# A fused attention and expert layer: jobs spaced by what their readers need, two jobs for an expert tile, logits in the values' bank, and the first 48 score blocks issued twice

### What does this kernel compute?

```python
xn = layernorm(x)                                   # x: 4 x 1024 x 128, f32
# attention on xn: 8 heads of 16, q, k, v by low-rank factors (rank 32) and a bias
q, k, v = (einsum(einsum(xh, V), U) + b for ...)
attn = softmax(q @ k.T / sqrt(16)); a = attn @ v    # 1024 x 1024 scores for each of 4 x 8 heads
# experts on h = layernorm(xn) * ln_w + ln_b
logits = h @ router_w; e = argmax(logits); w = sigmoid(max(logits))
xe = h * w                                          # only for the token's own expert e of 8
routed = (silu(xe @ gate[e]) * (xe @ up[e])) @ down[e]     # 128 -> 256 -> 128
shared = silu(h @ sh_gate) * (h @ sh_up) @ sh_down
out = x + a + xn + routed + shared
```

### Which lines change?

`place` now finds a step that leaves each job as many steps before the next one as `NEED` says (it took the next free step). The three jobs of a routed tile (yx, gu, ht) become two: "tile" k multiplies tile k-2 by `down`, transposes the hidden rows of tile k-1 and the input of tile k. The logits leave bank 7 for bank 6, eight matmul instructions after each z job. The blocks of the first 48 steps are multiplied a second time into banks 2 and 3, where nothing reads them. The scatters and the gathers stand three steps apart for every two. At the start the factors have a semaphore of their own, the loads of chunks 2 to 7 wait for it, and the first group's pieces are issued from two queues. Projections of chunks 2 and 3 move behind step 0; buffers of the tiles become single.

```diff
+    NEED = {"tile": 2, "gu": 3, "gate": 3, "up": 2, "down": 2, "out": 2, "rank": 2, "q": 2, "k": 2, "x": 1, "v": 1, "z": 2, "nm": 1}
     taken, AT = {}, {}
 
+    def fits(n, kind):
+        return (n not in taken and all(n + d not in taken for d in range(1, NEED[kind]))
+                and all(NEED[taken[n - d][0]] <= d for d in range(1, 4) if n - d in taken))
...
-        while n in taken:
+        while not fits(n, kind):
...
-        place(BPH * (j + 1) + 5, "out", j)
+        place(BPH * (j + 1) + 4, "out", j)
     place(NGAP, "out", NHALF_G - 1)
     for c in range(NCH):
-        place(3 * c - LEAD + 2, "z", c)
-    ROUTE = place(-22, "lg", 0) + 1
+        place(4 * c - LEAD + 2, "z", c)
+    LOGITS = AT["z", NCH - 1] + 3
+    ROUTE = LOGITS + 1
     RANK = place(ROUTE + 8, "rank", 0) + 1
-    TILE0, TILE_STEP = 80, 9.0
-    for k in range(NS + 1):
-        n = place(TILE0 + int(k * TILE_STEP), "yx", k)
+    TILE0, TILE_STEP = 86, 9.1
+    for k in range(NS + 2):
+        n = place(TILE0 + int(k * TILE_STEP), "tile", k)
         if k < NS:
-            n = place(n + 2, "gu", k)
-            place(n + 3, "ht", k)
-    for c, n in zip(range(2, NCH), (-8, 14, 112, 134, 240, 262)):
-        n = place(n, "x", c)
-        n = place(n + 3, "q", c)
-        n = place(n + 3, "k", c)
-        place(max(n + 3, (c // 2 - 1) * 4 * NU // B + 3 if c >= 4 else 0), "v", c)
-    for c in range(NCH):
-        n = 40 + 52 * c
+            place(n + 3, "gu", k)
+    for b, n in zip(range(1, B), (4, 100, 220)):
+        for c in (G * b, G * b + 1):
+            n = place(n, "x", c)
+            n = place(max(n + 2, AT["k", c - 1] + 15 if c % 2 else 0), "q", c)
+            n = place(n + 2, "k", c) + 10
+        for c in (G * b, G * b + 1):
+            place(4 * NU // B * (b - 1) + 3 if b > 1 else AT["k", c] + 2, "v", c)
+    for c, n in zip(range(NCH), (8, 30, 54, 150, 200, 300, 440, 460)):
         for i in range(IC):
-            n = place(n, "gate", c * IC + i) + 4
-            n = place(n, "up", c * IC + i) + 4
+            n = place(n, "gate", c * IC + i) + 3
+            n = place(n, "up", c * IC + i) + 2
         place(n, "down", c)
     IX = {taken[n]: i for i, n in enumerate(sorted(taken))}
 
 
-    LOW_AT = {AT["k", c] + 8: c for c in range(2, NCH)}
-    PARTS_AT = {AT["k", c] + 14: c for c in range(2, NCH)}
-    XN_AT = {max(AT["x", c] - 8, -LEAD + 8 * c): c for c in range(2, NCH)}
+    LOW_AT = {AT["k", c] + 6: c for c in range(2, NCH)}
+    PARTS_AT = {AT["k", c] + 11: c for c in range(2, NCH)}
+    XN_AT = {AT["x", c] - 8: c for c in range(2, NCH)}
...
-    SCATTER = RANK + 18
-    GATHER = AT["yx", NS] + 8
-    ADD = GATHER + NT + 4
+    SCATTER_AT = {RANK + 19 + 3 * t // 2: t for t in range(NT)}
+    GATHER = AT["tile", NS + 1] + 4
+    GATHER_AT = {GATHER + 3 * t // 2: (t + NT - TB) % NT for t in range(NT)}
+    ADD = max(GATHER_AT) + 4
+    assert ADD < NGAP and AT["down", NCH - 1] < ADD
...
-        THR = U2[:, 0:512].rearrange("p (s n) -> p s n", s=2)
-        HR = U2[:, 512:1024].rearrange("p (s n) -> p s n", s=2)
-        HRT = U2[:, 1024:1536].rearrange("p (s n) -> p s n", s=2)
-        XS = U2[:, 2304:2304 + 2 * ROW].rearrange("p (s n) -> p s n", s=2)
-        XET = U2[:, 1792:2048].rearrange("p (s n) -> p s n", s=2)
-        OTM = U2[:, 1536:1792].rearrange("p (t h d) -> p t h d", t=TC, h=HG)
-        YS = U2[:, 2048:2304].rearrange("p (s n) -> p s n", s=2)
+        THR = U2[:, 0:256]
+        HR = U2[:, 256:512]
+        HRT = U2[:, 512:768]
+        XET = U2[:, 768:896]
+        OTM = U2[:, 896:1152].rearrange("p (t h d) -> p t h d", t=TC, h=HG)
+        YS = U2[:, 1152:1408].rearrange("p (s n) -> p s n", s=2)
+        XS = U2[:, 1920:1920 + 2 * ROW].rearrange("p (s n) -> p s n", s=2)
+        XT = (XNT0, U2[:, 1408:1920])
...
+                if c == 2:
+                    sp.wait_ge(f_in, 16 * N_F)
...
-            for piece in range(N_GROUP):
-                load_piece(0, piece)
+            for piece in range(0, N_GROUP, 2):
+                load_piece(sp, 0, piece)
...
-            pool.wait_ge(w_in, 16 * N_W)
+            pool.wait_ge(f_in, 16 * N_F)
...
+            normalize_twice(0)
+            normalize_twice(1)
             o.done(nc.gpsimd.memset(VST[:, :, :, :, :, :], 0.0))
             nc.gpsimd.memset(VST[:, :, :, :, :, DH:DH + 1], 1.0).then_inc(vst_zero, 1)
-            normalize_twice(0)
-            normalize_twice(1)
...
-            residual(0)
-            residual(1)
...
+                if n in (-12, -8):
+                    residual((n + 12) // 4)
...
+                if n in SCATTER_AT:
+                    t = SCATTER_AT[n]
...
+                if n in GATHER_AT:
+                    t = GATHER_AT[n]
+                    if n == GATHER:
                         for s in range(2):
                             pool.wait_ge(ys_out[s], 16 * ((NS + 1 - s) // 2))
                         pool.wait_ge(scat_out, 16 * NT)
-                    t = (t + NT - TB) % NT
...
+            act.wait_ge(pre_out, 16 * 4)
+            for piece in range(1, N_GROUP, 2):
+                load_piece(act, 0, piece)
...
-                if kind == "yx":
-                    if k:
-                        if k >= 3:
-                            act.wait_ge(ys_out[(k - 1) % 2], (k - 1) // 2 * 16)
-                        last = nc.scalar.activation(YS[:, (k - 1) % 2, :], PS[:, 7, 0:D], ACT.Copy)
+                if kind == "tile":
                     if k < NS:
-                        last = nc.scalar.activation(XET[:, k % 2, :], PS[:, 7, D:D + P], ACT.Identity, bias=LNC[:, 1:2],
+                        last = nc.scalar.activation(XET[:, :], PS[:, 7, 3 * P:], ACT.Identity, bias=LNC[:, 1:2],
                                                     scale=LNC[:, 0:1])
+                    if 1 <= k <= NS:
+                        last = nc.scalar.activation(HRT[:, :], PS[:, 7, P:3 * P], ACT.Copy)
+                    if k >= 2:
+                        if k >= 4:
+                            act.wait_ge(ys_out[k % 2], (k // 2 - 1) * 16)
+                        last = nc.scalar.activation(YS[:, k % 2, :], PS[:, 7, 0:D], ACT.Copy)
                     last.then_inc(misc_read, 1)
                 if kind == "gu":
-                    nc.scalar.activation(THR[:, k % 2, :], PS[:, 7, 0:I], ACT.Tanh, scale=XS[:, k % 2, D:D + 1]).then_inc(tile_th, 1)
-                if kind == "ht":
-                    nc.scalar.activation(HRT[:, k % 2, :], PS[:, 7, 0:I], ACT.Copy).then_inc(misc_read, 1)
+                    nc.scalar.activation(THR[:, :], PS[:, 7, 0:I], ACT.Tanh, scale=XS[:, k % 2, D:D + 1]).then_inc(tile_th, 1)
...
+                queries, keys = QS[0:KR, g % NBUF, head, qt * P:(qt + 1) * P], KS[0:KR, g % NBUF, head, kh * CH:(kh + 1) * CH]
+                mm4(PS[:, 4 + kh, :], queries, keys, start=True, stop=True).then_inc(a_ps, 1)
+                if m < LEAD:
+
+                    mm4(PS[:, 2 + kh, :], queries, keys, start=True, stop=True)
+
+            def logits(c):
+                if c == 0:
+                    pe.wait_ge(w_in, 16 * N_W)
+                pe.wait_ge(misc_read, IX["z", c] + 1)
+                for t in range(c * TC, (c + 1) * TC):
+                    last = mm(PS[:, 6, t * E:(t + 1) * E], XFT[:, t * P:(t + 1) * P], RW[:, :], start=True, stop=True)
+                return last
...
-                if kind == "yx":
+                if kind == "tile":
                     if k == 0:
                         pe.wait_ge(w3_in, 16 * N_W3)
                         pe.wait_ge(tile_expert, 1)
                         load_expert(0)
-                    else:
-                        expert = experts.pop(k - 1)
+                    if k >= 2:
+                        expert = experts.pop(k - 2)
                         for i in range(IC):
-                            last = mm(PS[:, 7, 0:D], HRT[:, (k - 1) % 2, i * P:(i + 1) * P], WD[:, expert, i, :],
+                            last = mm(PS[:, 7, 0:D], HRT[:, i * P:(i + 1) * P], WD[:, expert, i, :],
                                       start=(i == 0), stop=(i == IC - 1))
+                    if 1 <= k <= NS:
+                        for i in range(IC):
+                            last = nc.tensor.transpose(PS[:, 7, (1 + i) * P:(2 + i) * P], HR[:, i * P:(i + 1) * P], IDF[:, :])
                     if k < NS:
                         pe.wait_ge(xs_in[k % 2], (k // 2 + 1) * 16)
-                        last = nc.tensor.transpose(PS[:, 7, D:D + P], XS[:, k % 2, 0:D], IDF[:, :])
+                        last = nc.tensor.transpose(PS[:, 7, 3 * P:], XS[:, k % 2, 0:D], IDF[:, :])
                 if kind == "gu":
-                    mm(PS[:, 7, :], XET[:, k % 2, :], WGU[:, experts[k], :], start=True, stop=True).then_inc(misc_ps, 1)
+                    mm(PS[:, 7, :], XET[:, :], WGU[:, experts[k], :], start=True, stop=True).then_inc(misc_ps, 1)
...
-                    if kt == 0 and v:
+                    if v == 0:
```

(105 more changed lines are left out.)

### What does the profiler show before the change?

The page is one execution under the profiler, slowest core; times in us unless marked ns, Lnnn a source line. Parts: engine busy times, 40 slices in busy tenths (PEclk is TensorE's granted clock), DMA queues, the critical chain, the costliest instruction groups (busy, mean ns, idle before and its releaser), DMA issues.

```text
span 736.6 us, 18524 instructions
## 1 busy us (share of the span) xinstructions
PE 588.1 (80%) x7919; PEld 272.7 (37%) x7919; DVE 435.3 (59%) x806; ACT 376.1 (51%) x533; POOL 212.6 (29%) x278
## 2 busy tenths in 40 slices
PE   0638978797987888889789887897898898889575
PEld 0213723434433343344344333433443343335242
DVE  1856279575865555667557554665676567648400
ACT  0402017564663666546446664664464465537454
POOL 3996038771003141100003230200000000005772
PEclk9955559899999999999999999999999999989878
DMA  5283033136000010221110010130120000001114
GB/s 127 87 252 83 1 127 108 45 90 160 21 28 13 9 55 13 73 60 45 50 49 16 14 55 9 56 85 26 34 81 13 15 15 12 13 4 36 52 38 115
DMA packets 44533, 40.23 MB, mean 55 GB/s; under 512 B 7267, under 2 KB 36515, under 8 KB 44451
## 3 DMA queue, kind: packets, MB, share of 16 engines
q1 hardware_dynamic: 39907, 34.64, 16.5%
q0 software_dynamic: 2048, 4.23, 2.0%
q10 hardware_dynamic: 2496, 0.17, 0.3%
HBM read 23.08 MB, written 15.67 MB: 53 GB/s over the span
## 4 chain that ended last, share of the span: by engine, by line
PE 54%; DVE 18%; issue 11%; POOL 9%; ACT 4%; DMA 2%; SPq 1%; ACTq 1%; POOLq 0%
PE PS L827 30%; DVE MXP L668 8%; PE PS L978 8%; PE PS L937 6%; PE PS L931 4%; POOL ZALL L471 3%; POOL slot_x L462 3%; DVE U L779 2%; PE PS L906 2%; DVE U L778 2%; ACT U L541 2%; PE PS L942 1%; DVE HID L788 1%; PE PS L952 1%; PE PS L903 1%
## 5 line engine op out<-in xcount | busy, mean ns | idle before, releaser
L668 DVE TENSOR_REDUCE MXP<-PS 128x1 f32<-128x512 f32 x512 | 341.6, 689 | 236.7 <-PE PS L827 235.2
L541 ACT ACTIVATE U<-PS 128x1024 f32<-128x1024 f32 x256 | 256.6, 1023 | 93.9 <-PE PS L827 93.0
L827 PE MATMUL PS<-KS,QS 96*32 96x512 bf16 x2048 | 216.1, 407 | 26.2 <-DMA KS<-split_scr 13.3
L827 PE MATMUL PS<-QS,KS 99*32 99x512 bf16 x2048 | 160.9, 385 | 3.3 <-ACT U L541 3.2
L978 PE MATMUL PS<-U,VST 128*32 128x256 f32 x2048 | 157.4, 383 | 0.6 <-ACT U L541 0.6
L827 PEld LDWEIGHTS PS<-KS,QS 96*32 96x32 bf16 x2048 | 55.6, 95 | 153.0 <-DVE MXP L668 95.5
L416 POOL TENSOR_TENSOR RES<-RES,U 128x256 f32<-128x256 f32 x16 | 11.6, 728 | 265.1 <-DVE U L804 265.1
L978 PEld LDWEIGHTS PS<-U,VST 128*32 128x32 f32 x2048 | 66.8, 112 | 42.6 <-issue 9.0
L827 PEld LDWEIGHTS PS<-QS,KS 99*32 99x32 bf16 x2048 | 59.2, 98 | 47.6 <-ACT U L541 9.2
L389 POOL CAST NMP<-NMF 128x16 bf16<-128x16 f32 x48 | 9.9, 206 | 152.1 <-DVE NMF L675 150.1
L937 PE MATMUL PS<-WGU,U 128*128 x78 | 44.8, 657 | 6.1 <-DVE U L804 2.2
(11 more groups left out here) (127 smaller groups left out, 531.2 us busy)
## 6 DMA issues: line engine op xcount, KB each, us to landing
QS<-split_scr SPq DMA_DIRECT2D x48, 128.0 KB, 2.8
KS<-split_scr SPq DMA_DIRECT2D x48, 128.0 KB, 3.1
split_scr<-PARTS SPq DMA_DIRECT2D x14, 384.0 KB, 3.2
U<-slot_x SPq DMA_DIRECT2D x39, 65.0 KB, 1.8
slot_y<-U SPq DMA_DIRECT2D x39, 64.0 KB, 1.5
slot_x<-U SPq DMA_DIRECT2D x1, 2275.0 KB, 10.1
RES<-in_x_dram SPq DMA_DIRECT2D x8, 256.0 KB, 5.0
out_dram<-RES SPq DMA_DIRECT2D x3, 512.0 KB, 3.2
```

The lines of the kernel that those rows point to most:

```text
L541: nc.scalar.activation(PR[:, (v % 2) * 2 + hp], PS[:, 2 * hp:2 * hp + 2, :], ACT.Exp, scale=SCALE).then_inc(p_done, 1)
L668: nc.vector.tensor_reduce(MXP[:, i % 2, j // 2, j % 2:j % 2 + 1], PS[:, 4 + j % 2, :], AX.X, ALU.max).then_inc(a_max, 1)
L827: last = mm(dst[cols], lhsT[:, cols], rhs, **flags)
```

### What were the times without the change?

| what | before |
|---|---|
| time, median of 3 | 735.57 us (735.39 to 736.07) |
| the profiled execution | 738.42 us, span 736.6 us |
| mean granted clock of TensorE | 0.928 |
| PE busy | 588.1 us, 80% |
| DVE busy | 435.3 us, 59% (512 row maxima of 689 ns: 341.6 us) |
| ACT busy | 376.1 us, 51% (256 exps of 1023 ns: 256.6 us) |
| POOL busy | 212.6 us, 29% |
| chain of waits | PE 54%, DVE 18%, issue 11%, POOL 9%, ACT 4%, DMA 2% |
| steps -48 to -1 (maxima ahead of the first scores) | 47.1 to 109.6 us |

### Faster or slower?

Run time went down by 12.7%.

| | before | after |
|---|---|---|
| time, median | 735.48 us | 641.85 us |
| ratio | | 0.8726 (95% interval 0.8711 to 0.8741) |
| the profiled execution, its span | 738.42, 736.6 us | 642.04, 640.3 us |
| mean granted clock of TensorE | 0.928 | 0.966 |
| PE busy | 588.1 us | 557.4 us |

The time fell by 93.6 us. Between the two profiled executions it is 96.3 us, because that of before ran 2.9 us above its median. Three moments can be found in both traces: the first block of the row maxima, the first matmul of the scores for the exp, and the last such matmul.

A forecast was written before the change was run, and what follows sets the result against it. It took VectorE's pace to bound the 48 steps, waits on the shared bank's readers to cost the middle, and GpSimd to become the end. 735.6 - 7 - 22 - 22 + 4 = 688.6 us; predicted 689 us, between 666 and 711.

The forecast's parts named there:

- The middle: From 180 to 650 us: spacing jobs by their readers removes about a third of TensorE's 68 us of waits, 22 us.
- The lead: The 48 steps of row maxima: clock rises, logits hide beside maxima, near VectorE's pace plus routing, about 38 us; net 22 us less.
- The start: Before the row maxima: factors no longer wait for the router's weights, twelve loads are halved over two queues; 7 us less.
- The end: TensorE's 11.13 us wait for negated maxima goes, but GpSimd's later gathers and 8.64 us of additions finish last; adds 4 us.

### Why was the prediction right and where it was wrong?

The prediction gave 689 us, between 666 and 711, and the time is 641.85 us: the direction was right, the gain twice what was forecast (93.6 us for 47 us). Below, the lead is the 48 steps of row maxima ahead of the first matmul of the scores for the exp, the middle runs from there to the last such matmul, and the end is the rest.

**The main cause** of the gain is that TensorE waits far less for the readers of the one bank that all jobs share: these waits fell from 67.4 to 20.5 us in the middle, and all of TensorE's idle time there from 97.1 to 30.4 us. The largest single part behind that is the spacing: jobs no longer stand closer in that bank than their readers need. Spacing put alone into the kernel before (three steps behind each tile product and each shared gate) took the time from 735.1 to 697.9 us, and the waits for readers of the bank from 67.4 to 32.7 us. Taken out of the kernel after, it cost 34.0 us, with the same matmuls and the same clock, and TensorE's idle time in the middle doubled from 30.4 to 60.2 us. By the table of jobs, 24 of the 39 tile products before had the next job one or two steps behind them, and none after. Spacing is not the whole, however: the kernel after without it still took 675.9 us, some 59 us less than before.

The trace of before shows the mechanism at one tile product:

```profile
207.03 0.47 ACT L576 ACTIVATE U<-PS,U 128x256 f32<-128x256 f32 x1 [0.93 <-PE PS L937]
207.98 0.41 DVE L778 SCALAR_TENSOR_TENSOR U<-U,PS 128x256 f32<-128x256 f32 x1
208.42 0.48 DVE L779 SCALAR_TENSOR_TENSOR U<-U,PS 128x256 f32<-128x256 f32 x1
...
208.96 1.06 PE L827 MATMUL PS<-XFT,SHGU 128*32 128x512 f32 x8 [1.21 <-DVE U L779]
```

ScalarE's tanh of 0.47 us and two operations of VectorE (0.41 and 0.48 us) read the product in turn. Until the last of them is done, the next job's matmuls stand at the head of TensorE's queue, here for 1.21 us, with scores and values behind them that need nothing from that bank.

The Trainium skill's "Perfetto Trace Analysis", section "Optimizing Tensor Performance", has it that independent groups of matmuls should rotate through different PSUM banks, so that the reads of one overlap the matmuls of the next. The trace agrees: with one bank for all jobs the reads overlap only if other work is ordered between the jobs, and 32 us (taken out of the kernel after) to 39 us (put into the kernel before) of the middle hung on that order.

**The middle, the term that failed.** The prediction had the mechanism right: it read 68 us of waits between 180 and 650 us, mostly on readers of the shared bank. But it took off only "about a third", 22 us. The stretch that answers to it (150 to 560 us) now has 20.8 us of idle time in 410 us, so some 47 us went, over two thirds. No row stood behind the third; the list of waits would have sized it. Over the whole middle 67.4 of the 94.3 us of named waits were for readers of the shared bank, 20.0 us for GpSimd's negated maxima and 6.3 us for row maxima and exps. Of the 67.4 us, 46.9 us went.

The forecast also left out two smaller things. On either side of that stretch the middle had 29 us of idle time, of which the forecast took off only the 11.1 us for the last negated maxima; 9.7 us are left. And TensorE's busy time in the middle fell by 17.2 us. A part of that goes with the clock, which was 0.93 from 109.6 to 180 us and 0.86 from 650 to 725 us, and is now 0.97 from 84.3 to 150 us and 1.00 from there on. Another does not: two jobs for a tile, put alone into the kernel before, took 6.3 us off the busy time at the same mean clock of 0.98.

Three parts of the change, each put alone into the kernel before, shortened the middle by 38.6 us (spacing), 18.6 us (scatters and gathers spread, so that GpSimd is less late with the maxima) and 17.3 us (two jobs for a tile). If they simply added up, that would be 74.5 of the 83.9 us. With the 32.1 us that spacing was worth in the kernel after it is 68.0 us. So between 9 and 16 us of the middle were not isolated; they lie among the new places of the other jobs in the table, the logits' move to the other bank and the projections moved behind step 0.

**The lead, too much.** The prediction took 22 us off the 48 steps, on the argument that with the clock up the stage runs near VectorE's pace, 38 us. The clock did rise, and without the doubled blocks it did not and the lead was 10.4 us longer; that step holds. Its reason was weak, however: the stretch of before that it read as a clock raised by a densely busy TensorE (109 to 113 us, 1.00) has TensorE busy for 2.91 of 4 us, and for 3.63 of 4 us just ahead of it, while it was busy for 22.48 of 26 us from 47 to 73 us, and for all of 73 to 87 us, at 0.50. These rows don't tell which work raises the clock, so that the doubled blocks did was in part luck. And the lead took 47.0 us, only 15.5 us less, since TensorE bounds its first two thirds. Two groups of four steps in the timeline of after (start us, us, engine, line, tiles), and a window over some six such groups (stretch, length, busy of PE, PEld, DVE, ACT, POOL, clock, DMA share, GB/s):

```profile
47.02 0.66 PE L924 MATMUL PS<-IDF,ZALL 128*128 128x128 f32 x4
47.52 0.96 PE L900 MATMUL PS<-RW,XFT 128*128 128x8 f32 x8
...
48.41 1.05 PE L839 MATMUL PS<-KS,QS 96*32 96x512 bf16 x16
48.86 2.49 DVE L681 TENSOR_REDUCE MXP<-PS 128x1 f32<-128x512 f32 x4 [1.23 <-PE PS L839]
...
49.60 1.21 PE L839 MATMUL PS<-KS,QS 96*32 96x512 bf16 x16
50.74 0.66 PE L924 MATMUL PS<-IDF,ZALL 128*128 128x128 f32 x4
```

```profile
44.00:68.00 24.00, 23.10 (x287) 12.62 (x286) 15.46 (x25) 5.44 (x7) 11.17 (x14) 1.00 0.34 74
```

From one transpose to the next, 47.02 to 50.74, are 3.72 us, in which VectorE has 2.49 us of maxima and then waits 1.23 us for TensorE: the transposes, the logits and the doubled blocks stand in one row. From 44 to 68 us TensorE is busy for 23.10 of 24 us and VectorE for 15.46 us. The mis-sized term is the pace of such a group, 3.72 us and not VectorE's 2.8 us. Behind 68 us, where the routing runs, the clock fell to 0.50 once more (from 76 to 80 us).

The Trainium skill's "TensorE: Matmul & The Clock Gate", section "What's actually happening", says that "the default state is throttled, and activity releases the throttle". The trace agrees in part: after the idle 15.8 us ahead of the first block the clock was 0.50, and with the blocks doubled it was 1.00 within 3 to 4 us. But with each block multiplied once TensorE was busy for 9.25 of 10 us and the clock stayed at 0.50, and there the measurement decides: being busy was not enough.

**The start** was right in kind: 7 us forecast, 9.8 us measured to the first block (47.1 to 37.3 us). It was read from the two traces and not isolated.

**The end** was right in kind and near in size. TensorE's wait of 11.1 us for the last negated maxima is gone, and GpSimd became the last to finish. In the kernel after, the chain of waits reaches back only to 627.7 us, so the end is read from the timeline:

```profile
619.58 0.63 PE L970 MATMUL PS<-IDF,OSB 128*128 128x128 f32 x4 [0.81 <-ACT OSB L546]
...
622.89 0.95 POOL L481 DMA_INDIRECT ZALL<-slot_y,DSTI  x1 [0.30 <-issue]
625.52 8.53 POOL L489 TENSOR_TENSOR RES<-RES,ZALL 128x1024 f32<-128x1024 f32 x4 [1.68 <-DMA ZALL<-slot_y,DSTI]
634.01 0.73 POOL L428 TENSOR_TENSOR RES<-RES,U 128x256 f32<-128x256 f32 x1
```

TensorE is done at 620.2 us, but the last gather is issued at 622.9, the 8.53 us of additions follow, and the last addition of an output comes behind them in GpSimd's order. From the last matmul of the scores to the end are 24.5 us where it was 11.6 us: 12.9 us given back for the 11.1 us gained at the end of the middle, a net of +1.8 us against the +4 us forecast.

### What carries over to other kernels?

Where many small jobs share one bank, count for each kind how long its readers hold it, in steps of the work that runs between, and place the next job behind that. An in-order engine pays for every job placed too early, with all the work queued behind it. To size such a change, sum the waits whose releaser is a reader of that bank, over the whole span, instead of taking a share of the idle time; here 46.9 of 67.4 us of them went. Then look for which engine is last once the waits are gone; here the end, now GpSimd's, grew by 12.9 us.

### What was not expected of the hardware?

With each block multiplied once in the kernel after, TensorE stayed at a granted clock of 0.50 for the whole 57 us of the lead, though it was busy for 9.25 of 10 us from 60 to 70 us. Matmuls whose results nobody reads made the lead 10.4 us shorter, and the kernel 8.3 us by the medians. With the doubled blocks put alone into the kernel before, logits of 8 columns, back to back with TensorE busy for 11.0 of 11 us, ran at a mean clock of 0.64 directly behind a stretch at 1.00. In these runs a busy TensorE was no sign by itself that its clock is kept up.
